# Expansion of a spectral filter as float32 products on row groups, with dummy products beside the first pairs

### What is the reference?

```python
B, C, H, W = x.shape                      # 16, 256, 128, 128, float32
x_proj = einsum('mc,bchw->bmhw', w_in, x) # 16 modes
fs = fftshift(fft2(x_proj, norm='ortho'))
mag_avg = abs(fs).mean(axis=1)            # energy of 180 angular bins outside a disc
energy = segment_sum(mag_avg * high_mask, bin_idx)
peaks = two highest local maxima of the smoothed energy
gain = 1.2 near a peak's angle, 0.8 elsewhere outside the disc, 1.0 inside
x_enh = ifft2(ifftshift(fs * gain), norm='ortho').real
out = x + einsum('cm,bmhw->bchw', w_out, x_enh)
```

### What does the change do?

The split into bf16 parts, the picks, the casts of the stack and the work of GpSimd go. The second inverse transform is done for four chunks of rows at once into one bank (32 rows of the image: 8 chunk products), and ScalarE copies the 512 columns as float32 to SBUF. The chunks are ordered so that two rows of 16 modes fill one row group of 32 partitions. `w_out` stands twice in every row group, beside zeros, as float32. One product of 32 partitions and 512 columns then gives 4 rows of 128 channels; a pair of products on neighbouring row groups gives 8 rows of one channel half, and VectorE adds that in one instruction of 1024 elements as before. There are three buffers of two banks for the pairs, not two. Each of the first six pairs of an image has four dummy bf16 products ahead of it. The channel halves of two tiles are taken in turn from tile 2 on, and the projection and the turning of a tile stand one step apart. The list of tables is shorter accordingly.

The diff, cut to its core:

```diff
@@ -32,17 +32,19 @@
 PARTS = 3
 WARM_BEFORE = {13: 8, 14: 12, 15: 4}
+WARM_PAIRS = 6
 AHEAD = 2
 LEAD = 1
-UNITS = 2 * TILES
-UROWS = ROWS // 2
-PAIRS = TILES // 2
-PAIR_AT = {2 * pair - 2: pair for pair in range(2, PAIRS)}
-TERMS = [(0, 0), (1, 0), (2, 0), (0, 1), (1, 1), (2, 1), (0, 2), (1, 2)]
-TERMS_OF = [(0, 3), (3, 6), (6, 8)]
+PAIRS = 2 * TILES
+BLOCKS = 4
+BLOCK_TILES = TILES // BLOCKS
+BROWS = H // BLOCKS
+CHUNK = 4
+BLOCK_AT = {2: 1, 6: 2, 10: 3}
+ORDER = [(0, 0), (0, 1), (1, 0), (1, 1)] + [
+    (t + i, k) for t in range(2, TILES, 2) for k in range(NK) for i in range(2)]
+DONE = [max(n for n, (tile, _) in enumerate(ORDER) if tile == t) + 1 for t in range(TILES)]
 HIGH_RATIO, ALPHA, BETA = 0.3, 1.2, 0.8
...
@@ -104,6 +97,12 @@
     return tiers
+def row_order():
+    h = np.arange(H // 2).reshape(BLOCKS // 2, 2, BANDS, CHUNK)
+    return h.transpose(0, 3, 2, 1).reshape(-1)
 def transform_tables():
...
@@ -129,7 +128,7 @@
         "fold_re": np.concatenate([fold_cos, fold_sin]),
         "fold_im": np.concatenate([fold_cos, -fold_sin]),
-        "back_h": np.concatenate([fold_cos.T, fold_sin.T], axis=1),
+        "back_h": np.concatenate([fold_cos.T[:, row_order()], fold_sin.T[:, row_order()]], axis=1),
         "back_w": np.concatenate([re_rows, im_rows]),
         "sine_back_w": np.concatenate([im_rows[1:], im_rows[0:1], -re_rows[63:], -re_rows[:63]]),
...
@@ -162,9 +161,7 @@
         xs = sb("x_slots", [P, SLOTS, NK, ROWS * W])
         mats_sb = sb("mats_sb", [P, mats.shape[1]])
         w_in_sb = sb("w_in_sb", [P, NK, BAND])
-        w_terms = sb("w_terms", [P, C], BF16)
-        pick = sb("pick", [P, PARTS, ROWS, len(TERMS) * M], FP8)
+        w_out_sb = sb("w_out_sb", [P, 2, C])
         theta_sb = sb("theta_sb", [P, 2, HW_])
         onehot_sb = sb("onehot_sb", [P, onehot_len], FP8)
...
@@ -201,10 +194,7 @@
         GW = MG * HW_
         room = sb("room", [P, 7 * GW])
-        stack = [room[:, 256 + 256 * s:512 + 256 * s].bitcast(BF16) for s in range(2)]
-        y_parts = [room[:, 768 + 384 * s:1152 + 384 * s].bitcast(BF16).rearrange("p (i n) -> p i n", i=PARTS)
-                   for s in range(2)]
-        y_rest = room[:, 1536:1792]
+        y_sb = [room[:, 512 * s:512 * s + 512] for s in range(2)]
         parts = sb("magnitude_parts", [P, PARTS * HW_ + BAND - PARTS], BF16)
         energy = sb("energy", [P, NBINS + 2])
         gain = sb("gain", [P, HW_])
...
@@ -217,6 +207,7 @@
         turned = spectrum[:].rearrange("p m k -> p (m k)")[:, 0:H * M]
         by_mode = turned.rearrange("p (h m) -> p m h", m=M)
+        turned_rows = turned.rearrange("p (d b i n) -> p d b i n", d=2, b=BLOCKS // 2, i=CHUNK)
         squares = [room[:, g * 2 * GW:(g + 1) * 2 * GW].rearrange("p (c n) -> p c n", c=2) for g in range(2)]
         roots = [room[:, (4 + g) * GW:(5 + g) * GW] for g in range(2)]
...
@@ -238,11 +229,10 @@
-        expanded = [ps[:, 2 * u:2 * u + 2, :] for u in range(2)]
-        terms = [ps[:, 4 + 3 * s, :] for s in range(2)]
-        pj = ps[:, 5, 0:2 * W]
-        tr = ps[:, 5, 2 * W:4 * W].rearrange("p (r n) -> p r n", r=2)
-        yp = ps[:, 6, 0:2 * W]
+        expanded = [ps[:, 2 * n:2 * n + 2, :] for n in range(3)]
+        pj = ps[:, 6, 0:2 * W]
+        tr = ps[:, 6, 2 * W:4 * W].rearrange("p (r n) -> p r n", r=2)
+        yp = ps[:, 7, :].rearrange("p (i n) -> p i n", i=CHUNK)
...
@@ -331,7 +316,7 @@
                 sp.dma_start(xs[:, slot], x_tiles[b.number, t]).then_inc(x_loaded[slot], 16)
             def store(b, t):
-                sp.wait_ge(added, b.at(UNITS, 2 * t + 2))
+                sp.wait_ge(added, b.at(PAIRS, DONE[t]))
                 slot = b.slot(t)
                 sp.dma_start(out_tiles[b.number, t], xs[:, slot]).then_inc(slot_free[slot], 16)
...
@@ -392,80 +378,66 @@
                     mm = nc.tensor.transpose(tr[:, to, :], pc[:, W * r:W * r + W], matrix["ident"])
                 mm.then_inc(transposed, 1)
-            def keep_warm(products, bank=6):
+            def keep_warm(products, bank=7):
                 for _ in range(products):
-                    nc.tensor.matmul(ps[:, bank, 0:C], w_terms[:, 0:P], w_terms[:], start=True, stop=True,
+                    nc.tensor.matmul(ps[:, bank, 0:C], idle[:, 0:P], idle, start=True, stop=True,
                                      skip_group_check=True)
-            def filter_rows(b, pair):
-                if pair == 0:
+            def filter_rows(b, block):
+                if block == 0:
                     pe.wait_ge(v_copied, b.at(GROUPS, GROUPS))
                 else:
-                    pe.wait_ge(y_rested, b.at(PAIRS, pair))
-                for i in range(2):
-                    t = 2 * pair + i
-                    above = min(t, TILES - 1 - t)
+                    pe.wait_ge(y_copied, b.at(BLOCKS, block))
+                late = block >= BLOCKS // 2
+                half_block = BLOCKS - 1 - block if late else block
+                for i in range(CHUNK):
+                    rows = CHUNK - 1 - i if late else i
                     for sine in range(2):
-                        table = matrix["back_w" if not sine else "sine_back_w" if t < TILES // 2 else "late_sine_back_w"]
-                        at = P * (TILES // 2 * sine + above)
-                        mm = nc.tensor.matmul(yp[:, W * i:W * i + W], turned[:, at:at + P], table,
+                        table = matrix["back_w" if not sine else "late_sine_back_w" if late else "sine_back_w"]
+                        mm = nc.tensor.matmul(yp[:, i, :], turned_rows[:, sine, half_block, rows, :], table,
                                               start=(sine == 0), stop=(sine == 1), skip_group_check=True)
                 mm.then_inc(y_ready, 1)
-            def pick_terms(b, u):
-                pair, i = divmod(u // 2, 2)
-                for r in range(UROWS):
-                    row = UROWS * (u % 2) + r
-                    stands = row if u // 2 < TILES // 2 else ROWS - 1 - row
-                    for part in range(PARTS):
-                        mm = nc.tensor.matmul(terms[u % 2][:, W * r:W * r + W], pick[:, part, stands, :],
-                                              y_parts[pair % 2][:, part, W * i:W * i + W],
-                                              start=(part == 0), stop=(part == PARTS - 1), skip_group_check=True)
-                mm.then_inc(picked, 1)
-            def expand(b, u):
-                pe.wait_ge(stacked, b.at(UNITS, u + 1))
-                if u >= 2:
-                    pe.wait_ge(added, b.at(UNITS, u - 1))
-                if (u + 2) % 4 == 0 and u + 2 < UNITS:
-                    pe.wait_ge(y_split, b.at(PAIRS, (u + 2) // 4 + 1))
-                for k in range(NK):
-                    mm = nc.tensor.matmul(expanded[u % 2][:, k, :], w_terms[:, P * k:P * k + P], stack[u % 2],
-                                          start=True, stop=True, skip_group_check=True)
+            def expand(b, n):
+                t, k = ORDER[n]
+                block = t // BLOCK_TILES
+                pe.wait_ge(y_copied, b.at(BLOCKS, block + 1))
+                if n >= 3:
+                    pe.wait_ge(added, b.at(PAIRS, n - 2))
+                if n < WARM_PAIRS:
+                    keep_warm(4, 2 * (n % 3))
+                for i in range(2):
+                    chunk = 2 * (t % BLOCK_TILES) + i
+                    stands = 2 * BANDS - 1 - chunk if block >= BLOCKS // 2 else chunk
+                    g, e = stands % BANDS, stands // BANDS
+                    rows = slice(BAND * g, BAND * g + BAND)
+                    mm = nc.tensor.matmul(expanded[n % 3][:, i, :], w_out_sb[rows, e, P * k:P * k + P],
+                                          y_sb[block % 2][rows, :], start=True, stop=True,
+                                          tile_position=(BAND * g, 0), skip_group_check=True)
                 mm.then_inc(ex_ready, 1)
             def stream(old, new):
                 if old:
-                    keep_warm(10, 7)
+                    keep_warm(10, 5)
                     filter_rows(old, 0)
-                    keep_warm(10, 7)
-                    filter_rows(old, 1)
-                    pe.wait_ge(y_split, old.at(PAIRS, 1))
-                    keep_warm(1, 7)
-                    pick_terms(old, 0)
+                    keep_warm(4, 5)
                 lead, ahead = (LEAD, AHEAD) if old else (0, 0)
-                for s in range(max(TILES + lead, TILES + 1) if new else TILES + 1):
-                    for u in (2 * s, 2 * s + 1):
-                        if old and 1 <= u <= UNITS:
-                            expand(old, u - 1)
-                        if old and u + 1 < UNITS:
-                            pick_terms(old, u + 1)
-                        if u % 2 == 0 and old and s in PAIR_AT:
-                            filter_rows(old, PAIR_AT[s])
-                        if new and ahead <= s - lead < TILES:
-                            if u % 2 == 0 and s - lead in WARM_BEFORE:
```

(142 more changed lines are left out.)

### Where does the old version spend its time?

How to read it: one execution, slowest core, us unless ns; L and a number is a source line. 1 busy time by engine, 2 the same in 40 slices (tenths; PEclk the granted TensorE clock), 3 DMA queues, 4 the chain that set the end, 5 groups by cost and what they waited for, 6 DMA issues and landing times.

```text
span 1631.6 us, 40162 instructions
## 1 busy us (share of the span) xinstructions
PE 1466.3 (90%) x17172; PEld 1086.3 (67%) x17360; DVE 1058.1 (65%) x1890; ACT 660.5 (40%) x1473; POOL 75.3 (5%) x116
## 2 busy tenths in 40 slices
PE   5799897999989999898999989899899998989977
PEld 1476775767767666676767767676676766767665
DVE  7377574766756666575765766567576675757667
ACT  1334343443534434343443534344244343534433
POOL 0000000000000000000000000000000000000000
PEclk9999999999999999999999999999999999999999
DMA  9649799697997979899697997969979797997938
GB/s 343 250 152 385 310 366 358 256 394 304 382 384 290 396 263 385 333 352 396 252 381 283 390 392 269 389 261 410 356 288 393 285 378 314 378 383 260 397 138 353
DMA packets 140832, 540.52 MB, mean 331 GB/s; under 512 B 8944, under 2 KB 9456, under 8 KB 140656
## 3 DMA queue, kind: packets, MB, share of 16 engines
q1 hardware_dynamic: 140656, 537.95, 85.9%
HBM read 269.48 MB, written 268.44 MB: 330 GB/s over the span
## 4 chain that ended last, share of the span: by engine, by line
PE 53%; DMA 30%; DVE 10%; ACT 3%; issue 2%; SPq 1%; DVEq 0%
DMA out<-x_slots 18%; PE ps L427 14%; DMA x_slots<-in_x 12%; PE ps L381 10%; PE ps L441 9%; PE ps L415 6%; PE ps L532 4%; PE ps L398 3%; PE ps L483 3%; PE ps L392 2%; DVE x_slots L735 2%; DVE spectrum L873 1%; PE ps L492 1%; ACT room L614 1%; DVE spectrum L774 1%
## 5 line engine op out<-in xcount | busy, mean ns | idle before, releaser
L735 DVE TENSOR_TENSOR x_slots<-ps,x_slots 128x1024 f32<-128x1024 f32 x512 | 617.9, 1220 | 165.1 <-PE ps L441 155.8
L427 PEld LDWEIGHTS ps<-room,pick 128*128 128x128 fp8e4 x6144 | 384.2, 98 | 114.2
L427 PE MATMUL ps<-room,pick 128*128 128x128 bf16 x6144 | 423.8, 219 | 0.0
L585 ACT CAST room<-ps 128x512 bf16<-128x512 f32 x512 | 299.6, 585 | 306.5 <-PE ps L427 305.2
L381 PE MATMUL ps<-x_slots,w_in_sb 128*32 128x256 f32 x4096 | 289.6, 402 | 68.7 <-DMA x_slots<-in_x 50.2
L441 PE MATMUL ps<-room,w_terms 128*128 128x512 bf16 x836 | 264.9, 380 | 21.2 <-issue 10.4
L561 ACT COPY projected<-ps 128x256 f32<-128x256 f32 x256 | 95.3, 372 | 303.4 <-PE ps L381 303.4
L381 PEld LDWEIGHTS ps<-x_slots,w_in_sb 128*32 128x32 f32 x4096 | 111.1, 112 | 159.5 <-DMA x_slots<-in_x 65.3
L398 PE MATMUL ps<-w_terms 128*128 128x256 bf16 x1440 | 193.9, 275 | 0.0
L398 PEld LDWEIGHTS ps<-w_terms 128*128 128x128 bf16 x1440 | 137.0, 99 | 31.9 <-issue 12.8
L415 PE MATMUL ps<-mats_sb,spectrum 128*128 128x128 f32 x1024 | 143.5, 282 | 14.1 <-DVE spectrum L873 10.6
(11 more groups left out here) (77 smaller groups left out, 973.3 us busy)
## 6 DMA issues: line engine op xcount, KB each, us to landing
x_slots<-in_x SPq DMA_DIRECT2D x256, 1024.0 KB, 8.7
out<-x_slots SPq DMA_DIRECT2D x256, 1024.0 KB, 10.0
mats_sb<-in_mats SPq DMA_DIRECT2D x1, 609.5 KB, 4.3
x_slots<-in_w_out_t SPq DMA_DIRECT2D x8, 16.0 KB, 5.5
x_slots<-in_bin_numbers SPq DMA_DIRECT2D x1, 90.0 KB, 3.3
theta_sb<-in_theta SPq DMA_DIRECT2D x1, 65.0 KB, 3.9
x_slots<-in_bins SPq DMA_DIRECT2D x1, 65.0 KB, 3.6
swing_sb<-in_swing SPq DMA_DIRECT2D x1, 32.5 KB, 3.2
```

The lines of the kernel that those rows point to most:

```text
L427: mm = nc.tensor.matmul(terms[u % 2][:, W * r:W * r + W], pick[:, part, stands, :], y_parts[pair % 2][:, part, W * i:W * i + W], start=(pa ...
L585: nc.scalar.copy(stack[u % 2], terms[u % 2]).then_inc(stacked, 1)
L735: nc.vector.tensor_tensor(rows, expanded[u % 2], rows, ALU.add).then_inc(added, 1)
```

### What were the times without the change?

| what | value |
|---|---|
| median of 3 runs | 1620.03 us (1618.14 to 1623.46) |
| profiled execution | 1633.37 us, span 1631.6 us |
| PE busy | 1466.3 us, 90% |
| DVE busy | 1058.1 us, 65% |
| ACT busy | 660.5 us, 40% |
| DMA queue q1, share of 16 engines | 85.9% |
| moved | 540.52 MB, mean 331 GB/s |
| mean granted clock | 0.983 |

### What happened to the run time?

New time over old: 1.0489, so slower.

The changed kernel took 1701.24 us (median of 4 runs, 1695.52 to 1706.03) against 1621.74 us before: a ratio of 1.0489, with a 95% interval of 1.0438 to 1.0539. It is slower by about 80 us, outside the forecast range.

The account below looks back on a forecast made before the run. The prediction held the kernel bound by DMA and one chain, not TensorE: 12 us off over 15 images plus 6 in the last, 18 less, with 4 allowed against it for the clock, giving 1606 us, range 1580 to 1650.

Parts of the forecast that it names:

- dry stretch: Before an image's first store: DMA share 0.00 between 785 and 790 us, slots full, the store waiting for first sums.
- a mid-stream at a steady 414 GB/s: Middle of an image's stream: DMA share 1.02 at 414 GB/s, so removed picks, casts and splits gain nothing there.
- chain into the first store: From filter products to an image's first store: 6.9 us instead of 7.7, 0.8 less, 12 us over 15 images.
- The overlap of the row groups: TensorE's pairs of products: two row groups taken to run in parallel, as the projection's column groups do.
- the groups not overlapping: Strongest other way, no chance of its own: a pair takes 1.8 us, a tile about 5.7, the kernel about 1900.
- The last image: Final image's 32 additions, spanning 44.2 us: stores would bound it near 40, and 6 us were taken off.
- The clock: TensorE idling in every tile of the stream lowers its granted clock, costing a few us an image; 4 us allowed in all.

### Why was the prediction wrong?

**The main cause.** In this kernel SyncE stores a tile of the old image and then loads one of the new image into a slot that is free again. The forecast (1606 us) followed the work only to an image's first store and took everything behind it as given: "one image costs its transfers plus this dry stretch", where the dry stretch is the time in which DMA waits for the first sums. That step failed. The dry part was about right: what is left of an image beside its transfers went from 8.5 to 8.0 us, where 0.8 less had been forecast. The transfers did not stay: worked out from the landings in the two traces, those of one image took 95.0 us instead of 90.3 (the path from the first store to the last load's landing 62.9 instead of 59.6), about 70 us over 15 images, nearly all of the 72.7 us by which the profiled execution grew. The picture of a mid-stream at a steady 414 GB/s was wrong for the kernel before already, where 800 to 805 us runs at 199 GB/s; the change made such stretches about twice as frequent, 21 of 62 steps of 1 us under 350 GB/s instead of 11 of 59.

**What is shown to cause a part of it.** The third store came 9.4 us behind the first instead of 6.1. Each of the first six pairs has four dummy products ahead of it, 0.61 us together, so that pairs come every 1.60 us, and the seventh pair, which completes the third tile, stands behind 2.05 us of filter products for a later block. With the dummies out the kernel took 1668 us instead of 1701, with only the filter block moved behind that pair 1684, with both 1659. Of these 42 us about 15 are the chain into the first store, which is 1 us shorter without dummies; the other 27, a third of the loss, go with the third store as far as these runs tell. The reverse shows it too: the old kernel, with nothing changed but 3 us of dummy products ahead of its third tile, had its third store at 8.4 us and went from 1620 to 1648 us. How a late third store costs this time is seen only in part: DMA stood idle for 1.4 us of an image's path from first store to last landing instead of 0.2, and the rest is transfers at a lower rate with DMA counted busy, whose cause is open.

**What stays open.** Without dummies and with the filter later the kernel still took 1659 us against 1620. It has its third store as early as before and reaches the first store 1.4 us sooner (6.3 us behind the filter products, not 7.7), but the first projection of the next image, which needs that image's first load, starts 2.9 us behind the energy sums and not 1.3, and the transfers still take 92.7 us. Holding back the last store of an image brought that wait to 1.5 us and not the time down (1661 us); completing tiles one by one (1670) or holding back the fourth store (1656) did not mend it either. What slows those transfers was not found. That float32 pairs disturb DMA is neither shown nor ruled out for this rest; the old kernel has like stretches without any such pair, and with a late third store more of them (transfers 92.1 us).

**The overlap of the row groups: right.** The two row groups of a pair were taken to overlap, and four did: two pairs on four groups took 1.14 us together, where one pair took 1.13. The Trainium skill, "TensorEngine Tiling (Array Packing)", section Key Properties, says that different tiles of the array can execute products in parallel; the trace agrees with these numbers. The about 1900 us that the forecast put on the groups not overlapping did not come.

**The chain into the first store: right in kind, half in size.** From the first filter product to the first store it was put at 6.9 us instead of 7.7 and measured 7.3. The four dummies were put at 0.4 us and stand in the trace at 0.61; the pair was put at 0.9 us and took 1.13, which is four times the 0.28 us that the forecast itself had read for a quarter of the columns. The second pair had dummies ahead of it as well, which the sum left out: it came 1.60 us behind the first. The same miss, carried on to the seventh pair, is part of the late third store above. And what was gained went into a new wait: the next image's first tile has to be projected before the inverse transform, its load landed later, and the time until that projection grew from 1.3 to 2.1 us.

**The last image: wrong.** 6 us were to come off, although the bound named beside it, stores of 40 us in place of additions of 44.2, leaves only about 4. Its additions ran from 1652.51 to 1695.18 us, 42.7 us against 44.2, with VectorE waiting behind the dummies and three filter blocks; from the first store's issue to the last landing it took 47.9 us against 47.5 before.

**The clock: no cause.** The forecast allowed 4 us for it. It fell, from a mean of 0.983 to 0.925, with TensorE idle in the late stream. With 20 dummies ahead of each of four late tiles it stood at 0.968 and the kernel took 1706 us, as slow as without. The two fastest variants of the changed kernel (1656 and 1659 us) ran at about 0.92.

### What carries over to other kernels?

Where DMA bounds a kernel and loads wait for stores, follow the chain to the second and third store, not only to the first: a third store 2.3 us later in each image cost the old kernel 29 us. Dummy products that hold the clock are paid for when they stand between products that a store waits for, and work for later blocks belongs behind the product that completes the next tile (17 us here). A DMA share of 1.0 is not a constant rate: read the GB/s beside it.

### What did the runs show of the hardware that was not expected?

DMA can be counted busy and move a third less: in the kernel after, windows at a share of 0.9 to 1.0 with 281 to 320 GB/s stand between windows of up to 419. The kernel before has such stretches too, only fewer: 119 to 201 GB/s in each 1 us from 801 to 805 us, at a share of 0.8 to 1.2. In the trace's packet records a packet of 4 KB takes 0.16 us in full flow; between 761 and 766 us after the change 45 of 374 took over 0.3 us and the longest 1.7, with 13 to 17 in flight. In several images after the change such a stretch came back every 11 to 12 us, about the time of a store from issue to landing (10.9 us at the median); why is open.
